# Attention opening: first four heads scored as float32 products, two row groups at a time

## The edit

The first group is scored straight from the float32 queries and keys, which ScalarE evicts from the projection into buffers that share memory with the first stack buffers. A head has 16 rows, and four heads that lie 32 partitions apart (0, 2, 4, 6) form a group, so that the two heads of a pair use different row groups of TensorE. In the first group the units of two heads alternate: tile 0 of both heads, tile 1 of both, and so on. A pair of products is issued back to back. The selector matrices, the selector products and VectorE's splitting of the first parts are gone; GpSimd splits those parts now, for the second group (heads 1, 3, 5, 7), and VectorE combines masks and `adj` for all four tiles of the first sequence. Heads are grouped by twos in all sequences (`head(g, j)`). The ring of masked scores has 15 buffers instead of 13, and `pt` has 20 buffers handed out in sets of four instead of a ring of 22.

The diff, cut to its core (renamed or dropped semaphores, allocations and the new place of each head in the output are left out):

```diff
@@ -31,14 +31,13 @@
 
 
 Q_PART = [0, 0, 0, 1, 1, 2]
-K_PART = [0, 1, 2, 0, 1, 0]
 PAIR_RUNS = [(0, 3), (3, 5), (5, 6)]
 STORES = (len(Q_PART), 3)
 
 BATCH_STEPS = 64
 QK_RING = 3
-SP_RING = 13
-PT_RING = 22
+SP_RING = 15
+PT_SETS = 5
 LAG = 7
 PV_AT, PV_EVERY = 5, 4
 BY_VECTOR = (1, 3, 6, 8, 12, 14)
@@ -47,13 +46,8 @@
 WARM = {"start": 15}
 
 
-BY_TENSOR = 2
-
-
-START = [(-15, "xT", 0, "act", 4), (-15, "xT", 1, "act", 5), (-13, "k", 0, "act", 3), (-11, "q", 0, "act", 6),
-         (-10, "sk", 0, "act", 3), (-9, "sk", 1, "act", 4), (-8, "q", 1, "dve", 0), (-7, "sq", 0, "act", 5),
-         (-6, "sq", 1, "act", 6)]
-START_LATER = [(4, "k", 1, "dve"), (6, "v", 0, "dve"), (8, "v", 1, "dve"), (11, "v", 2, "dve"), (14, "v", 3, "dve")]
+START = [(-15, "xT", 0, "act", 4), (-15, "xT", 1, "act", 5), (-13, "k", 0, "act", 3), (-11, "q", 0, "act", 6)]
+START_LATER = [(2, "q", 1, "dve"), (5, "k", 1, "dve"), (8, "v", 0, "dve"), (10, "v", 1, "dve"), (12, "v", 2, "dve"), (14, "v", 3, "dve")]
 PROJECTIONS = [6, 8, 12, 15, 39, 42, 55, 57, 60, 63]
 FIRST_PROJECTIONS = [17, 19, 22, 26]
 DIVISION = 4
...
@@ -444,9 +437,15 @@
         for s in range(LAG, UNITS + LAG):
             act_before.append(act_before[-1] + by_act(s))
 
-        def products_of(n):
-
-            return 4 * (n // 16) + n % 4 + 1
+        pt_place, pt_free_at = {}, {}
+        free_sets = [(list(range(4 * i, 4 * i + 4)), 0) for i in range(PT_SETS)]
+        for G in range(4 * B):
+            for h in range(4):
+                places, products = free_sets.pop(0)
+                for kt in range(4):
+                    pt_place[16 * G + 4 * h + kt], pt_free_at[16 * G + 4 * h + kt] = places[kt], products
+            for kt in range(4):
+                free_sets.append(([pt_place[16 * G + 4 * h + kt] for h in range(4)], 4 * G + kt + 1))
 
         def wait_moved(eng, s):
 
@@ -463,7 +462,23 @@
 
         def parts_made(eng, n):
 
-            eng.wait_ge(*((s_parts0, 4 - 2 * n) if n < 2 else (s_parts, n - 1)))
+            eng.wait_ge(s_parts, (2, 1)[n] if n < 2 else n + 1)
+
+        def head(g, j):
+
+            return 8 * (g // 2) + g % 2 + 2 * j
+
+        def unit(h, qt):
+
+            return 8 * (h // 2) + 2 * qt + h % 2 if h < 4 else 4 * h + qt
+
+        def head_of(u):
+
+            return 2 * (u // 8) + u % 2 if u < 16 else u // 4
+
+        def tile_of(u):
+
+            return u % 8 // 2 if u < 16 else u % 4
 
         def mask_place(b, qt):
 
...
@@ -521,11 +534,11 @@
                     sp.wait_ge(s_stored[i], 16 * STORES[i] * (2 * b + g // 2 + 1))
                 if G >= QK_RING:
                     sp.wait_ge(s_score, 16 * (G - QK_RING + 1))
-                lo_h = 0 if G else BY_TENSOR
-                sp.dma_start(qs[G % QK_RING][:, lo_h:4, :], q_d[b, 4 * g + lo_h:4 * g + 4].rearrange("h k d t -> (k d) h t")).then_inc(s_qkin[G % QK_RING], 16)
+                heads = slice(head(g, 0), head(g, 3) + 1, 2)
+                sp.dma_start(qs[G % QK_RING][0:96, :, :], q_d[b, heads].rearrange("h k d t -> (k d) h t")).then_inc(s_qkin[G % QK_RING], 16)
                 for lo, hi in PAIR_RUNS:
-                    src = k_d[b, 4 * g + lo_h:4 * g + 4, 0:hi - lo].rearrange("h k d t -> (k d) h t")
-                    sp.dma_start(ks[G % QK_RING][DH * lo:DH * hi, lo_h:4, :], src).then_inc(s_qkin[G % QK_RING], 16)
+                    src = k_d[b, heads, 0:hi - lo].rearrange("h k d t -> (k d) h t")
+                    sp.dma_start(ks[G % QK_RING][DH * lo:DH * hi, :, :], src).then_inc(s_qkin[G % QK_RING], 16)
 
             for i in range(2):
                 sp.dma_start(x1[:, 2 * i:2 * i + 2, :], x_v[:, 2 * i:2 * i + 2, :]).then_inc(s_x0[i], 16)
...
@@ -658,11 +660,10 @@
                 wait_job(pool, "qk"[k % 2], b, k // 2)
                 if n >= 2:
                     pool.wait_ge(s_stored[n % 2], 16 * STORES[n % 2] * (n // 2))
-                if n in (2, 3):
-                    wait_job(pool, ("sq", "sk")[n % 2], 0, BY_TENSOR - 1)
                 q, p = q32[n % 2], parts[n % 2]
-                link(pool.tensor_copy(p[:, 0, :], q[:, :]))
-                link(pool.tensor_tensor(q[:, :], q[:, :], p[:, 0, :], ALU.subtract))
+                whole = first_qk[n] if n < 2 else q
+                link(pool.tensor_copy(p[:, 0, :], whole[:, :]))
+                link(pool.tensor_tensor(q[:, :], whole[:, :], p[:, 0, :], ALU.subtract))
                 link(pool.tensor_copy(p[:, 1, :], q[:, :]))
                 pool.tensor_tensor(p[:, 2, :], q[:, :], p[:, 1, :], ALU.subtract).then_inc(s_parts, 1)
 
...
@@ -737,9 +736,7 @@
                     link(pool.affine_select(out=earlier[:, :], in_=same_e[:, :], compare_op=ALU.is_gt, fill=0.0,
                                             base=0, pattern=[[1, P]], channel_multiplier=-1))
                 if s == -1:
-                    for qt in range(2):
-                        build_am(0, qt)
-                    for k in range(2, 4):
+                    for k in (1, 0, 2, 3):
                         split(0, k)
                 if s == 20:
                     add_bias(0)
...
@@ -819,8 +814,11 @@
                     n = int(j.kind == "k")
                     act.wait_ge(*((s_bqk, 16 * 2) if n else (s_bqs, 1)))
                     bias, scale = (bqk[:, 1, 0:1], 1.0) if n else (bq_scaled[:, 0:1], -1.0 / DH ** 0.5)
-                    act.activation(parts[n][:, 0, :], m[:, :], ACT.Identity, bias=bias, scale=scale).then_inc(s_high0, 1)
-                    i = act.activation(q32[n][:, :], m[:, :], ACT.Identity, bias=bias, scale=scale)
+                    for at in range(0, S, S if n else S // 2):
+                        i = act.activation(first_qk[n][:, at:at + (S if n else S // 2)], m[:, at:at + (S if n else S // 2)],
+                                           ACT.Identity, bias=bias, scale=scale)
+                        if n == 0 and at == 0:
+                            i.then_inc(s_q0, 1)
                 i.then_inc(s_done["act"], 1)
 
             def high_part(e, k, j):
@@ -959,21 +957,23 @@
                 dve.wait_ge(s_dve, chain[0])
 
             def add_mask(u):
-                b, qt = u // BATCH_STEPS, u % 4
+                b, qt = u // BATCH_STEPS, tile_of(u)
                 dve.wait_ge(s_score, u + 1)
-                if u % BATCH_STEPS < QT:
-                    dve.wait_ge(*((s_am0, u - 1) if 2 <= u < QT else (s_am, QT * b + qt + 1 - 2 * (b > 0))))
+                if u < 2 * QT and u % 2 == 0:
+                    dve.wait_ge(s_am0, qt + 1)
+                if b and u % BATCH_STEPS < QT:
+                    dve.wait_ge(s_am, QT * (b - 1) + qt + 1)
                 if u >= SP_RING:
-                    dve.wait_ge(s_tr, 4 * ((u - SP_RING) // 4 + 1))
+                    dve.wait_ge(s_tr, 4 * (head_of(u - SP_RING) + 1))
                 dve.tensor_tensor_reduce(sp[u % SP_RING][:, :], ps_s[u % 3][:, :], am[b % 2][:, qt, :], 1.0, LARGEST,
                                          ALU.add, ALU.min, mn[:, u % SP_RING:u % SP_RING + 1]).then_inc(s_added, 1)
 
             def move_pt(s):
                 dve.wait_ge(s_tr, s - LAG + 1)
                 n = s - LAG
-                if n >= PT_RING:
-                    dve.wait_ge(s_pv, products_of(n - PT_RING))
-                dve.tensor_copy(pt[n % PT_RING][:, :], ps_t[s % 3][:, :]).then_inc(s_evd, 1)
+                if pt_free_at[n]:
+                    dve.wait_ge(s_pv, pt_free_at[n])
+                dve.tensor_copy(pt[pt_place[n]][:, :], ps_t[s % 3][:, :]).then_inc(s_evd, 1)
 
             def statistics(n, b, t):
                 if n == 1:
...
@@ -1048,17 +1048,6 @@
                     link(dve.transpose(turned, m[:, 0:P]))
                     last = dve.tensor_copy(logits[:, QT * b:QT * b + QT, :], turned.rearrange("p (q e) -> p q e", e=32)[:, :, 0:E])
                 last.then_inc(s_done["dve"], 1)
-
-            def first_low_parts(kind):
-
-                n = int(kind == "k")
-                q, p, made = q32[n], parts[n], 2 * (n == 0)
-                dve.wait_ge(s_high0, 2 - n)
-                wait_job(dve, kind, 0, 0)
-                link(dve.tensor_tensor(q[:, :], q[:, :], p[:, 0, :], ALU.subtract))
-                dve.tensor_copy(p[:, 1, :], q[:, :]).then_inc(s_parts0, 1)
-                dve.wait_ge(s_parts0, made + 1)
-                dve.tensor_tensor(p[:, 2, :], q[:, :], p[:, 1, :], ALU.subtract).then_inc(s_parts0, 1)
 
             def shared_empty(kind, b, i):
 
@@ -1112,19 +1101,14 @@
                 if s == -13:
                     dve.wait_ge(s_bqk, 16 * 2)
                     dve.tensor_scalar(bq_scaled[:, :], bqk[:, 0, :], -1.0 / DH ** 0.5, None, ALU.mult).then_inc(s_bqs, 1)
-                if s == -11:
-                    first_low_parts("k")
-                if s == -9:
-                    first_low_parts("q")
-                    first_am(2)
+                if s in (-11, -10):
+                    first_am(s + 11)
                 if s == 0:
                     dve.wait_ge(s_setup, 4)
```

(84 more changed lines are left out.)

## The computation

```python
x = x + xattn(layernorm(x), ctx, ctx, adj, mask, ...)

Q = heads(query, Wq, bq)          # [b, 16, 512, 16]
K = heads(key, Wk, bk)
V = heads(value, Wv, bv)
scores = einsum('bhqd,bhkd->bhqk', Q, K) / sqrt(16) + adj
scores = where(mask == 0, -inf, scores)
weights = softmax(scores, axis=-1)
out = einsum('bhqk,bhkd->bhqd', weights, V)   # then Wo, bo
```

## Baseline

| what | us |
|---|---|
| median of 3 runs | 745.03 (744.7 to 745.23) |
| the profiled execution: its own time | 744.35 |
| its span in the profile | 742.3 |
| PE busy | 705.8 (95%) |
| DVE busy | 600.6 (81%) |
| ACT busy | 488.9 (66%) |
| POOL busy | 241.9 (33%) |

### One profiled run, no edit

How to read it: one execution, slowest core, us unless ns; L and a number is a source line. 1 busy time by engine, 2 the same in 40 slices (tenths; PEclk the granted TensorE clock), 3 DMA queues, 4 the chain that set the end, 5 groups by cost and what they waited for, 6 DMA issues and landing times.

```text
span 742.3 us, 14887 instructions
## 1 busy us (share of the span) xinstructions
PE 705.8 (95%) x5234; PEld 561.1 (76%) x5234; DVE 600.6 (81%) x1432; ACT 488.9 (66%) x828; POOL 241.9 (33%) x235
## 2 busy tenths in 40 slices
PE   7999999999999999999899997999999999999994
PEld 4555666656566656556577787999999999999994
DVE  4987988899789887985789729888888888888752
ACT  3688887878787898894421117666666666666641
POOL 7419606270354600024101211333333333333323
PEclk9999999999999999999999999999999999999998
DMA  7683555342451324000600147777777776677622
GB/s 256 195 221 109 151 154 127 83 125 55 136 154 45 93 45 128 30 1 1 199 29 1 44 144 226 210 205 204 207 205 207 203 205 198 198 198 201 168 43 28
DMA packets 78380, 100.80 MB, mean 136 GB/s; under 512 B 5744, under 2 KB 55280, under 8 KB 78320
## 3 DMA queue, kind: packets, MB, share of 16 engines
q1 hardware_dynamic: 72176, 91.65, 41.6%
q0 software_dynamic: 6144, 8.39, 6.5%
HBM read 82.20 MB, written 17.83 MB: 135 GB/s over the span
## 4 chain that ended last, share of the span: by engine, by line
PE 74%; DVE 12%; ACT 6%; issue 5%; POOL 1%; DMA 1%; DVEq 0%; ACTq 0%; SPq 0%; POOLq 0%
PE ps_t L1324 11%; PE ps_u L1335 7%; PE ps_t L1414 7%; PE ps_t L1415 7%; PE ps_t L1416 7%; PE ps_s L1306 5%; PE ps_s L1529 4%; PE ps_s L1528 4%; PE ps_s L1530 4%; PE ps_m L1368 3%; ACT sp L794 3%; PE ps_u L1415 2%; PE ps_u L1416 2%; PE ps_u L1414 2%; DVE sp L968 2%
## 5 line engine op out<-in xcount | busy, mean ns | idle before, releaser
L794 ACT ACTIVATE sp<-sp,mn 128x512 f32<-128x512 f32 x256 | 182.0, 726 | 35.1 <-DVE mn L968 34.2
L968 DVE CUSTOM_DVE_ANT_0 sp<-ps_s,am 128x512 f32<-128x512 f32 x256 | 172.4, 685 | 30.0 <-PE ps_s L1306 29.1
L1324 PEld LDWEIGHTS ps_t<-ident,sp 128*128 128x128 f32 x1024 | 119.8, 141 | 78.5 <-issue 37.6
L1324 PE MATMUL ps_t<-ident,sp 128*128 128x128 f32 x1024 | 155.7, 277 | 6.7 <-ACT pt L801 3.4
L1414 PE MATMUL ps_t<-x_hi,w_hi 128*128 128x256 f32 x384 | 111.0, 289 | 2.1 <-DVE x_lo L1241 1.5
L1416 PE MATMUL ps_t<-x_hi,w_lo 128*128 128x256 f32 x384 | 108.6, 283 | 0.0
L1415 PE MATMUL ps_t<-x_lo,w_hi 128*128 128x256 f32 x384 | 108.5, 283 | 0.0
L765 POOL DMA_INDIRECT xg<-xn_rows,idx x32 | 40.4, 1261 | 208.1 <-DVE wt L1236 203.2
L801 ACT ACTIVATE pt<-ps_t 128x512 f32<-128x512 f32 x160 | 94.9, 594 | 16.2 <-PE ps_u L1335 13.6
L1306 PE MATMUL ps_s<-ks,qs 96*128 96x512 bf16 x256 | 97.6, 383 | 0.9 <-DVE mn L968 0.8
L934 ACT ACTIVATE gl<-ps_t 128x256 f32<-128x256 f32 x96 | 36.8, 384 | 78.3 <-PE ps_t L1416 77.2
(11 more groups left out here) (237 smaller groups left out, 1455.1 us busy)
## 6 DMA issues: line engine op xcount, KB each, us to landing
raw<-in_WgT SPq DMA_DIRECT2D x32, 512.0 KB, 4.0
raw<-in_WuT SPq DMA_DIRECT2D x32, 512.0 KB, 3.8
wd<-in_WdT SPq DMA_DIRECT2D x32, 512.0 KB, 4.1
q_stacks<-parts SPq DMA_DIRECT2D x48, 128.0 KB
qs<-q_stacks SPq DMA_DIRECT2D x15, 384.0 KB, 4.4
mk<-in_mask SPq DMA_DIRECT2D x14, 256.0 KB, 6.3
k_parts<-parts SPq DMA_DIRECT2D x24, 128.0 KB
am<-in_adj SPq DMA_DIRECT2D x3, 1024.0 KB, 7.6
```

Source lines behind the costliest of these rows:

```text
L794: act.activation(sp[u % SP_RING][:, :], sp[u % SP_RING][:, :], ACT.Exp, bias=mn[:, u % SP_RING:u % SP_RING + 1], scale=-1.0).then_inc(s_ex ...
L968: dve.tensor_tensor_reduce(sp[u % SP_RING][:, :], ps_s[u % 3][:, :], am[b % 2][:, qt, :], 1.0, LARGEST, ALU.add, ALU.min, mn[:, u % SP_RIN ...
L1324: i = pe.transpose(ps_t[s % 3][:, P * qt:P * qt + P], sp[(4 * h + qt) % SP_RING][:, P * kt:P * kt + P], ident[:, :])
```

## A guess before measuring

The opening was taken as bound by the chain to the first scores, then VectorE, then TensorE from about 43.5 us. Scores 5.8 us earlier, less 1 to 2 us lost, gave 745.0 - 4.0 = 741.0 us, between 738.8 and 744.4.

## Timing with the edit

| what | before | after |
|---|---|---|
| median of 6 runs each, us | 745.27 (744.7 to 748.22) | 753.54 (749.17 to 753.69) |
| profiled execution: time, us | 744.35 | 753.5 |
| its span, us | 742.3 | 751.7 |
| mean granted clock of TensorE | 0.994 | 0.976 |
| first score starts, us | 20.22 | 14.29 |

The account below looks back on a forecast made before the run.

Parts of the forecast that it names:

- The scores begin near 14.4 us in place of 20.2: Opening: with scores reading evicted float32 queries and keys, the first score was to start 5.8 us earlier.
- The two row groups of a pair run side by side, so eight pairs take 6.9 us: First group's scores on TensorE: one float32 score costs 0.86 us, sixteen run as eight overlapping pairs in 6.9 us.
- TensorE's sum grows by only 0.8 us, and of the head start of 5.8 us only 1 to 2 us are lost: TensorE's opening: 2.6 us of selector products and 3.5 us of bfloat16 scores go, 6.9 us of float32 scores come.
- VectorE's stretch moves forward by nearly the same amount: Opening after the first scores: VectorE loses six splitting operations, gets two mask tiles, and starts nearly 5.8 us earlier.
- The second group's operands, asked for at 25.45 us before and needed only after 40, come in time: Second group's operands: split by GpSimd, they come later relative to the scores, but were needed only after 40 us.
- Everything later keeps its work, so the shift at the opening reaches the end: After the opening: work unchanged, so the gain of 4.0 us should reach the end of the kernel.
- The strongest way to the other side: pairs don't overlap, 747 us: First group's scores: sixteen take 13.8 us, TensorE carries 7.7 us more, kernel ends about 747 us; chance of slower 0.10.

## Looking back

### Why the prediction was wrong

The forecast was 741.0 us, faster by 4. Measured were 753.5 us at the median, slower by about 8.

**The main cause.** In the opening of the changed kernel TensorE has score products on 16 of its 128 rows and longer waits than before (9.7 us in all between 13 and 60 us against 5.2, the longest 2.5 us against 1.3), and its granted clock fell: 0.67, 0.50 and 0.88 in the three stretches of 10 us from 20 to 50 us, where the kernel before had 0.83, 1.00 and 1.00. At half clock a pair of score products took 2.07 us in place of 1.13 and the second query product 3.78 us in place of 1.88. VectorE, the limit of that opening before, was busy 3.7 us of ten between 30 and 40 us. The first value product was evicted at 74.7 us, 12.0 us later than before.

That the half clock costs time was shown by products without use, put into TensorE's waits: the median fell by 6.4 us (to 747.1 us), with the clock at 1.00 up to 35 us. That the rows matter was shown by score products on 64 rows, with all else the same: the kernel took 748.7 us in place of 753.5, and its mean clock was 0.983 to 0.991 in every run in place of 0.971 to 0.980. A variant with products without use, the second query product ahead of the scores, and score products issued one by one points the same way. On 16 rows its profiled run, the third longest of ten (760.7 us), had TensorE busy 5.0 of 5 us in every stretch from 15 to 60 us at a clock of 0.50 to 0.92. On 128 rows the clock was 1.00, and all runs took 742.2 to 743.2 us. But four of the ten 16-row runs took only 747.8 to 749.1 us. What waits cost the clock by themselves was not separated, since the products in the waits used full rows, and more rows in use also mean other values in the products.

The Trainium skill, "TensorE: Matmul & The Clock Gate", section "Part 1: The HAM clock gate", says that the clock is halved unless activity releases it. The trace agrees in that added products held it at 1.00 up to 35 us. For an engine that the profile shows busy without a break and still at half clock, the measurement decides: rows in use count too.

**Point by point.**

- *The scores begin near 14.4 us in place of 20.2.* Right: 14.29 us.
- *The two row groups of a pair run side by side, so eight pairs take 6.9 us.* The mechanism was right. At full clock a pair is followed by the next product after about 1.06 us, and one 16-row product alone, in the variant without pairs, after 1.05 us: the second product of a pair is nearly free. The size was off, since 0.86 us was read from a product on 128 rows: 1.06 us a pair makes 8.5 us at full clock, and a pair took about 2.0 us at half clock. The Trainium skill, "TensorE: Matmul & The Clock Gate", section "Part 3: Packing small matmuls — row/col tiling", says that products at different tile positions run concurrently; the trace agrees.
- *TensorE's sum grows by only 0.8 us, and of the head start of 5.8 us only 1 to 2 us are lost.* This is the step that failed. Even at full clock the sum grows by 2.4 us, with 8.5 us for the pairs. And it priced every product at the full clock of the rows before, though those rows came from a TensorE that was busier. The trace before had a hint: its clock was 0.83 between 20 and 30 us, where TensorE was busy 8.49 of 10. In place of 1 to 2 us, the whole head start of 5.9 us and 12.0 us more were lost at the first value product. The change took the bfloat16 selector products out of that opening and put pairs on few rows in.
- *VectorE's stretch moves forward by nearly the same amount.* Wrong even at full clock. From the first score to the first eviction of a value product it took 42.5 us before (20.22 to 62.73), 60.4 us after, 55.5 us with the waits filled, and 50.2 us in the variant on 128 rows without pairs, whose clock was 1.00 throughout. So even that variant, at full clock, gave up more than its head start; with pairs no run held 1.00 throughout. VectorE waits for projections that stand between the pairs: 7.7 us for queries and keys in the run with filled waits. Moving the second query product to the front alone did not help (753.96 us), as the clock stayed low; with filled waits VectorE also had to wait 3.1 us for GpSimd, which still used the buffer. The masks cost time too: ahead of the third pair VectorE made a mask tile, with one step of 1.52 us, while TensorE stood 2.36 us. How much of the rest belongs to pairs that share three banks, to heads that alternate, or to the places of the projections was not separated.
- *The second group's operands, asked for at 25.45 us before and needed only after 40, come in time.* Right, though both times were misread: the transfer at 25.45 us carried heads 2 and 3 of the first group, the second group's was asked for at 27.32 us and its first score came at 38.01. After the change they were asked for at 27.24 us and needed at 52.47.
- *Everything later keeps its work, so the shift at the opening reaches the end.* Wrong by a term that the sum did not have. The sets of four buffers for the turned weights make the fifteen later groups 5.0 us shorter; alone, in the kernel before, they gave 740.9 us (ratio 0.9932, 0.991 to 0.9955). ScalarE's 12.8 us of waits for value products disappeared. The forecast says nothing of the sets, though the waits of ScalarE before named those products.
- *The strongest way to the other side: pairs don't overlap, 747 us.* The side was right, the reason wrong: the pairs did overlap.

**The sum.** 12.0 us lost up to the first value product, 5.0 us won by the buffer sets, 2.4 us lost behind the attention: 9.4 us of span. The last term is not tied to the change's work: stretches of low clock (0.66 from 370 to 375 us, 0.50 from 460 to 465) stand where the profile before had 1.00. The buffer sets alone and the variant on 128 rows lost 1.9 and 2.3 us in the same part, and the run with filled waits 0.2. Why they fall where they do stayed open.

### What to carry to other kernels

Price a product at the clock that the changed stream will be granted, not at the clock of the old rows: where a change thins out TensorE's work or uses few rows, read the granted clock in steps of 5 us and count products, since busy time looks the same at half clock. Work taken out of an opening may have kept the clock up; work without use in the waits is a cheap test of what the clock costs. And read each part of a diff against the waits of the steady stretch: a change of buffer order worth 5 us hid behind an opening that cost 12.

### What the runs showed of the hardware

- With pairs of float32 score products on 64 rows in place of 16, and the same stream and waits, the mean granted clock over the kernel was 0.983 to 0.991 (ten runs) in place of 0.971 to 0.980 (six runs), and the median 748.7 us in place of 753.5.
- In one run a TensorE that the profile shows busy in every stretch from 15 to 60 us had a granted clock of 0.50 to 0.92, with 16-row score products in its stream; with 128-row products in the same stream it was 1.00.
- That 16-row kernel also varied more from run to run: 747.8 to 766.7 us (ten runs) against 742.2 to 743.2 us (128 rows, five runs, another chip). The kernel before took 744.3 to 749.1 us in 14 runs.
- At full clock a 16-row float32 product of 512 columns takes 1.05 us from its start to the start of the next, and a 128-row one 0.86 us in the same stream: fewer rows were not cheaper. Two 16-row products on different row groups take 1.06 us together.
